# Inverting the softmax sums of even heads on GpSimd as a power instead of on VectorE

**Profile.** The page is one execution under the profiler, slowest core; times in us unless marked ns, Lnnn a source line. Parts: engine busy times, 40 slices in busy tenths (PEclk is TensorE's granted clock), DMA queues, the critical chain, the costliest instruction groups (busy, mean ns, idle before and its releaser), DMA issues. The chain is left out here.

```text
span 3690.4 us, 65967 instructions
## 1 busy us (share of the span) xinstructions
PE 2871.5 (78%) x18104; PEld 1909.1 (52%) x18104; DVE 3327.5 (90%) x14013; ACT 1886.3 (51%) x6025; POOL 1974.3 (53%) x3174
## 2 busy tenths in 40 slices
PE   2668878888888888788887888887878878865575
PEld 2445555555555555555555555555555555543223
DVE  6689999999999999999999999999999999999122
ACT  1246565656555555655565656555565656543100
POOL 1336565666665565656566565656565655655100
PEclk9588989888989998898889899998999898987667
DMA  6022322232322232232323232232323232334499
GB/s 205 38 89 78 101 87 86 90 97 81 98 86 84 89 95 86 87 101 81 95 82 97 84 95 85 89 100 81 95 87 92 84 94 80 97 125 129 139 389 318
DMA packets 362023, 396.18 MB, mean 107 GB/s; under 512 B 88851, under 2 KB 350518, under 8 KB 359734
## 3 DMA queue, kind: packets, MB, share of 16 engines
q1 hardware_dynamic: 357046, 387.78, 33.1%
q10 hardware_dynamic: 4608, 4.20, 0.3%
HBM read 202.62 MB, written 189.27 MB: 106 GB/s over the span
## 5 line engine op out<-in xcount | busy, mean ns | idle before, releaser
L1757 DVE MAX8 top<-shared 128x8 f32<-128x256 f32 x3456 | 1287.1, 413 | 0.0
L1765 DVE MATCH_REPLACE8 shared<-top,shared 128x256 f32<-128x256 f32 x3072 | 1233.5, 409 | 0.0
L1392 ACT ACTIVATE shared<-bank 128x512 f32<-128x512 f32 (+2 forms) x800 | 382.9, 487 | 459.5 <-PE bank L1302 160.6
L1320 PE MATMUL bank<-shared 128*64 128x256 f32 x3072 | 481.4, 440 | 56.5 <-ACT shared L1392 48.2
L966 POOL TENSOR_TENSOR scores<-scores,rel_in 128x512 f32<-128x512 f32 x256 | 325.7, 1273 | 330.3 <-ACT scores L1392 320.8
L974 POOL TENSOR_SCALAR shared<-scores,top 128x256 f32<-128x256 f32 x256 | 293.4, 1146 | 259.0 <-DVE top L1755 245.2
L992 POOL TENSOR_SCALAR shared<-shared,rsum 128x256 f32<-128x256 f32 x512 | 250.7, 502 | 249.7 <-DVE rsum L1779 222.3
L1320 PEld LDWEIGHTS bank<-shared 128*64 128x64 f32 x3072 | 211.8, 152 | 248.6 <-issue 136.2
L984 POOL TENSOR_SCALAR spare<-spare,rsum 128x128 f32<-128x128 f32 (+1 forms) x512 | 226.9, 462 | 209.4 <-DVE rsum L1659 209.3
L1278 PE MATMUL bank<-xnT,wqk 128*128 128x256 f32 x1024 | 298.7, 444 | 26.1 <-ACT xnT L1392 26.1
L1533 ACT ACTIVATE shared<-scores,nmax 128x256 f32<-128x256 f32 x512 | 242.7, 502 | 71.5 <-POOL nmax L946 65.0
(11 more groups left out here) (213 smaller groups left out, 6605.0 us busy)
## 6 DMA issues: line engine op xcount, KB each, us to landing
rel_scr<-rel_sb SPq DMA_DIRECT2D x256, 383.0 KB, 2.5
rel_in<-rel_scr SPq DMA_DIRECT2D x256, 256.0 KB, 3.0
att_scr<-shared SPq DMA_DIRECT2D x256, 256.0 KB, 2.1
shared<-att_scr SPq DMA_DIRECT2D x256, 127.0 KB, 2.2
spare<-in_w SPq DMA_DIRECT2D x18, 1024.0 KB, 13.8
w<-in_w SPq DMA_DIRECT2D x18, 1024.0 KB, 12.6
fc<-in_w SPq DMA_DIRECT2D x14, 1024.0 KB, 13.6
wqk<-in_w SPq DMA_DIRECT2D x7, 1024.0 KB, 14.1
```

What stands on the lines that cost most here:

```text
L1320: ins = pe.matmul(outs[i], v, probsT1[:, i, kc, :], start=(kc == 0), stop=(k > 0 and kc == NT - 1))
L1392: act.activation(dst, src, ACT.Copy, **kw).then_inc(done, 1)
L1757: last[t] = ch.step(dve.max(top[:, h % 2, t, r, :], src))
L1765: last[t] = ch.step(dve.match_replace(work[:, t, :], top[:, h % 2, t, r, :], src, NEG))
```

**Old kernel.**

- median of 3 runs: 3697.45 us (3693.98 to 3706.24)
- profiled execution: 3692.49 us, span 3690.4 us
- VectorE (DVE) busy in the span: 3327.5 us, 90%
- TensorE (PE) busy: 2871.5 us, 78%
- GpSimd (POOL) busy: 1974.3 us, 53%
- ScalarE (ACT) busy: 1886.3 us, 51%
- busy from 1500 to 1700 us: DVE, PE, ACT, POOL: 195.31, 168.01, 115.87, 119.67 us
- DVE's MAX8 / MATCH_REPLACE8 of the later rounds: 1287.1 us / 1233.5 us

**Computes.**

```python
# 16 images x 256 tokens x 256 channels, 16 heads of 64
top_vals = jax.lax.top_k(scores, 64)[0]
scores = jnp.where(scores < top_vals[..., -1:], -jnp.inf, scores)
attn = jax.nn.softmax(scores, axis=-1)      # exp(s - max) / sum
for i in range(3):
    v_curr = attn @ v_curr   # (+ attn @ rel_v for i == 0)
```

**Change tried.** The even heads' inverse is taken from VectorE and computed by GpSimd as sum to the power -1, just ahead of the scaling that uses it; a tile of -1.0 is added for it. VectorE's reciprocal after round 5 goes; the one for odd heads stays. ScalarE, ahead of writing the next even sums, waits for GpSimd's power instead of VectorE's reciprocal.

```diff
+        mone = sb("mone", [P, NT])
...
+                pool.memset(mone[:, :], -1.0)
...
+        even_ready = bsem("even_rowsum1_inverted")
...
                     def scale(h):
 
-                        if h >= 0:
-                            pool.wait_ge(rsum_ready, h + 1)
+                        if h >= 0 and h % 2:
+                            pool.wait_ge(rsum_ready, h // 2 + 1)
+                        if h >= 0 and h % 2 == 0:
+                            pool.wait_ge(e1_ready, h + 1)
+                            pool.tensor_tensor(rsum1[:, 0, :], sum1[:, 0, :], mone[:, :], ALU.pow)\
+                                .then_inc(even_ready, 1)
+                            pool.wait_ge(even_ready, h // 2 + 1)
                         for t in range(NT):
                             ins = pool.tensor_scalar(probs1[:, h % SLOTS, t, :], probs1[:, h % SLOTS, t, :],
                                                      rsum1[:, h % 2, t:t + 1], 1.0, ALU.mult, ALU.mult)
...
                         if h % 2 == 0 and h - 2 >= n.s0:
 
-                            act.wait_ge(rsum_ready, h - 1)
+                            act.wait_ge(even_ready, h // 2)
...
                             if r % 2:
                                 point(4 * h + r // 2)
-                            if r == 5 and h % 2:
-                                invert_sums(h - 1)
 
                     def invert_sums(h):
-                        if h % 2:
-                            dve.wait_ge(p1_ready, h // 2 + 1)
-                        else:
-                            dve.wait_ge(e1_ready, h + 1)
+                        dve.wait_ge(p1_ready, h // 2 + 1)
                         if h - 2 >= n.s0:
                             dve.wait_ge(scaled, n.s(h - 2))
-                        dve.reciprocal(rsum1[:, h % 2, :], sum1[:, h % 2, :]).then_inc(rsum_ready, 1)
+                        dve.reciprocal(rsum1[:, 1, :], sum1[:, 1, :]).then_inc(rsum_ready, 1)
```

**Forecast.** VectorE was taken to set the pace: 13 us of reciprocals and 22 us of waits won, together 35 us, less 6 us at turn ends, gave 3668 us, 8 times in 10 between 3649 and 3693.

**Effect.** The edit cost 0.6% of the run time.

| | before | after |
|---|---|---|
| median | 3696.69 us (3689.32 to 3706.24, 6 runs) | 3720.1 us (3710.38 to 3726.96, 6 runs) |
| profiled execution, span | 3692.49 us, 3690.4 us | 3720.74 us, 3718.7 us |
| busy: DVE, PE, ACT, POOL | 3327.5, 2871.5, 1886.3, 1974.3 us | 3328.0, 2871.0, 1883.9, 2056.8 us |

The ratio of after to before is 1.006, with a 95% interval of 1.004 to 1.008: the change made the kernel about 23 us slower.

The account below looks back on a forecast made before the run.

Parts of the forecast that it names:

- VectorE's reciprocals of 0.08 to 0.1 us: On VectorE, 128 even-head reciprocals with their waits go, about 0.1 us each with semaphores, winning 13 us in all.
- VectorE's pause of 2.0 us a turn at the even reciprocal: VectorE's wait for ScalarE's even exponentials, 33 us over 16 turns; some 1.4 us of each won, 22 us.
- The power on GpSimd, 0.76 us: On GpSimd ahead of the even scaling, 97 us in all, counted as hidden except perhaps at a turn's end.
- At a turn's end the longer GpSimd chain: Addition, power, scaling and another addition, 4.2 us, run against VectorE's last 4 us; 6 us taken as cost.
- The strongest way to the other side: Power delays GpSimd, TensorE and ScalarE; VectorE waits 0.76 us more at most head pairs; about 3730 us; slower by over 0.3%: 0.07.

**Why the prediction was wrong.**

Forecast were 3668 us, 30 us less than before; measured are 3720.1 us, 23 us more. The main cause is that the power stands right ahead of the scaling of the even head. That scaling heads a chain of two spills through DRAM and TensorE's band transposes, which paces the middle of every turn. The runs that show it: beside a kernel before of 3693.8 us, with the power moved up to an idle stretch of GpSimd, the same work took 3689.84 us; with it moved up for heads 4 and 5 alone, one head pair of eight, 3703.6 us (kernel before 3695.64 us); and with only the even head's write to DRAM held back until a power of 0.7 us was over, a kernel with an unused power behind each even scaling went from 3714.78 to 3733.4 us.

1. *VectorE's reciprocals of 0.08 to 0.1 us, 13 us in all, would be won.* Mis-sized. Without any inverse of even heads a turn was 0.29 us shorter, 4 us over 15 turns, and the kernel 3 us faster. Of the savings of the first 94 us of a turn (0.21 us) the stall in the middle left 0.07.

2. *VectorE's pause of 2.0 us a turn at the even reciprocal would be won but for 0.6, since the next point that needs ScalarE is the select (VectorE's masking of the odd head's exponentials): 22 us.* This step failed first. Between the reciprocal and the select, in the very turn that was read, stand the layer-0 maximum, which needs TensorE's scores, and the layer-0 reciprocal, which needs ScalarE's exponentials. With the inverse left out VectorE reached the first 1.15 us earlier and got past the second 0.07 us earlier; 28.2 us of new waits there stood for the 29.8 us that went. The pause was the pace of TensorE and ScalarE, shown at the first place where VectorE met it.

3. *The power on GpSimd, 0.76 us, would be hidden, as GpSimd stands 80 us in 200 and the transposes wait for the even scaling only later.* This step turned the sign. The share of idle time said nothing of the one place in question, where addition, power and scaling follow each other without a gap, and the DMA that waits for the scaling was left out. There the power ran beside VectorE's two selects and took 1.43 us, though its mean was 0.80 us. The four DMA starts came 0.7 to 0.8 us later in the mean of 14 turns and the band transposes 0.86 us, and VectorE lost 0.98 us in the middle of a turn. An unused power put at the same place in the kernel before cost 39 us.

4. *At a turn's end the longer GpSimd chain might cost 6 us.* Right in size, 0.44 us a turn, about 7 us. The way was another: GpSimd wasn't the last at the barrier, its addition collided with VectorE's last select, which took 1.48 us in place of 0.48.

5. *The strongest way to the other side: the power pushes GpSimd's chain and with it TensorE and ScalarE, at most head pairs, 3730 us.* The direction and the engines are what happened, but mostly at one head pair of eight, by the spills, with a second cost at the turn's end; and the savings that it set against this weren't there. It had been given a chance of 0.07.

In the traces the first 15 turns together are 18.1 us longer. The rest of the traced difference of 28 us lies ahead of the first full turn (2 us) and in the last turn and the experts behind it (8 us); no run isolated it.

A second reason why VectorE's pause brought nothing is TensorE's clock. The band transposes of heads 4 and 5 and the products with the relative keys behind them took TensorE 1.20 us together where the granted clock was at 2.4 GHz, and 2.18 us where it was at 1.2 GHz. In the mean of 14 turns they took 1.67 us before, 1.88 after, 2.11 with the power moved up and 1.97 with no inverse. So these last two kernels started the transposes 0.08 and 0.07 us earlier than before, and yet their layer-0 scores of the stall 0.49 and 0.18 us later. The kernel before shows the same from turn to turn. Of its turns whose transposes started between 85.5 and 86.0 us, five did this work in 1.2 to 1.3 us and lasted 201.0 us in the mean; three did it in 2.18 us and lasted 202.0 us. Ahead of the transposes TensorE had stood 2.3 us in the five and 3.8 us in the three. With the power moved up its work ahead of that gap came 1.2 us sooner, as VectorE no longer paused, and it stood 3.72 us there in the mean, against 3.07 before. No run held the clock fixed, so the traces show this cost and no experiment isolates it.

The rest stays open: with the unused power behind the scaling VectorE was 0.43 us late in the middle, though the transposes weren't late; their slower work makes 0.29 us of it.

**What to carry to other kernels.**

Ask of a producer what its result starts, not how busy its engine is: here 0.97 us in front of a DMA chain came out as 1.06 us at its far end in one turn and as 0.86 us in the mean of 14, and the far end set the pace. And a wait of the busiest engine is won only up to its next wait for the same slow partners, so list every wait up to the next meeting point before counting it. The cure was free: the sum of head 4 had lain ready for 6.2 us when the power began, and the same power, moved into a stretch in which GpSimd stood idle, cost nothing against a kernel with no inverse (3689.84 and 3690.48 us).

**What the runs showed of the hardware.**

VectorE's select, which reads two tiles from SBUF, and a GpSimd instruction that reads SBUF held each other up, for nearly as long as the other had left to run. The select of 0.48 us took up to 1.48 us beside an addition of 1.27 us, the scaling on GpSimd 1.69 us for 0.93, and the power 1.43 us for 0.72. The MAX8 and MATCH_REPLACE8, which read one tile, kept their means beside the longer GpSimd work (413 and 409 ns in both kernels). Either engine can be the one that is held.

The write and the read back of 256 and 127 KB followed each other at 2.13 us for the even head and 2.45 us for the odd one in the kernel after, from DMA start to DMA start. The last read's start and the transposes that needed it lie 2.25 us apart. The Trainium skill, page "DMA: Bandwidth & Descriptors", section "Anatomy of one DMA — SWDGE (gpsimd) path", gives a DMA of GpSimd's a fixed part of about 2.0 us and its bytes over 436 GB/s on top. By that sum, an estimate, the write would take 2.6 us and the read 2.3 us. For these DMAs of SyncE the read agrees, and the writes measured 2.13 and 2.45 us, less than the sum. From the first write to the transposes the chain took 7.3 us, against 12.6 us for a head.

The same four transposes of 128x128 took 0.63 us with the granted clock at 2.4 GHz and 1.05 to 1.09 us at 1.2 GHz. In the kernel before, turns that differ by this level at heads 4 and 5 and hardly in the start of the transposes differ by 1.0 us in length, which is nearly as much as the change cost a turn (1.26 us).
